# The experts' rows: low parts transposed by DMA, high parts by TensorE

**Profiler page.** One profiled execution on the slowest core, in us unless ns is written; L12 is line 12 of the kernel. 1 busy time (PEld: TensorE's weight loads), 2 busy tenths in 40 slices (PEclk: granted clock), 3 DMA queues, 4 the chain that ended last, 5 costly groups with the idle time before them and its releaser, 6 DMA issues. The chain is left out here.

```text
span 2160.1 us, 55717 instructions
## 1 busy us (share of the span) xinstructions
PE 1902.0 (88%) x20908; PEld 882.0 (41%) x20909; DVE 1652.1 (76%) x2076; ACT 1555.3 (72%) x3228; POOL 659.4 (31%) x963
## 2 busy tenths in 40 slices
PE   5886599999999999999999999999999799999940
PEld 3553133333333333333333333333332488888840
DVE  6666989899899998999988998889895234444447
ACT  4664088888888888888888888888888555555520
POOL 4222011122423333253232333432323133333320
PEclk9998599999999999999999999999999999999975
DMA  5775235331330312313223132230301345555549
GB/s 168 238 237 141 45 124 156 115 70 32 73 78 27 77 37 66 77 37 73 37 68 73 37 82 42 68 75 25 80 29 49 125 144 163 180 165 178 175 139 352
DMA packets 153830, 224.50 MB, mean 104 GB/s; under 512 B 22017, under 2 KB 108302, under 8 KB 153616
## 3 DMA queue, kind: packets, MB, share of 16 engines
q1 hardware_dynamic: 126928, 160.57, 29.0%
q0 software_dynamic: 13056, 33.65, 4.4%
q10 hardware_dynamic: 13632, 27.34, 3.3%
HBM read 125.39 MB, written 97.66 MB: 103 GB/s over the span
## 5 line engine op out<-in xcount | busy, mean ns | idle before, releaser
L1022 ACT ACTIVATE prob<-pS 128x512 f32<-128x512 f32 (+3 forms) x2560 | 1204.5, 535 | 202.9 <-PE pS L1079 167.7
L950 DVE TENSOR_REDUCE part_max<-pM 128x2 f32<-128x1024 f32 (+1 forms) x1024 | 1161.6, 1187 | 111.6 <-PE pM L1051 97.3
L1100 PE MATMUL pO<-prob,v_op 128*32 128x256 f32 (+1 forms) x9216 | 711.2, 380 | 26.8 <-ACT oT_sb L999 26.6
L1079 PE MATMUL pS<-q_op,k_op 50*128 50x512 f16 (+3 forms) x2560 | 523.5, 356 | 38.7 <-ACT prob L1022 38.5
L1051 PE MATMUL pM<-k_op,q_op 48*128 48x512 f16 (+3 forms) x2560 | 482.7, 354 | 41.0 <-DVE part_max L950 27.8
L1079 PEld LDWEIGHTS pS<-q_op,k_op 50*128 50x128 f16 x2560 | 148.1, 93 | 539.0 <-ACT prob L1022 484.3
L903 POOL TENSOR_SCALAR_AFFINE_SELECT prob<-prob 128x512 f32<-128x512 f32 x256 | 162.6, 635 | 645.0 <-ACT prob L1022 635.4
L1100 PEld LDWEIGHTS pO<-prob,v_op 128*32 128x32 f32 x9216 | 183.9, 108 | 337.6 <-issue 169.2
L1555 PE MATMUL pGU<-xgT,v_low 128*128 128x256 f16 x1728 | 202.9, 275 | 2.5 <-ACT xgT L1466 2.4
L1555 PEld LDWEIGHTS pGU<-xgT,v_low 128*128 x1728 | 169.1, 98 | 32.8 <-issue 4.2
L1051 PEld LDWEIGHTS pM<-k_op,q_op 48*128 48x128 f16 x2560 | 131.7, 95 | 75.9 <-DVE part_max L950 52.0
(11 more groups left out here) (166 smaller groups left out, 1342.8 us busy)
## 6 DMA issues: line engine op xcount, KB each, us to landing
slot_d<-clear ACTq DMA_DIRECT2D x36, 514.0 KB, 3.5
split_d<-parts SPq DMA_DIRECT2D x64, 256.0 KB, 2.5
rows<-xn_d SPq DMA_DIRECT2D x64, 256.0 KB, 3.3
ys<-y_d SPq DMA_DIRECT2D x32, 512.0 KB, 10.9
q_op<-split_d SPq DMA_DIRECT2D x96, 128.0 KB, 4.5
k_op<-split_d SPq DMA_DIRECT2D x96, 128.0 KB, 7.6
rows<-slot_d SPq DMA_DIRECT2D x36, 257.0 KB, 2.7
xg<-slot_d SPq DMA_DIRECT2D x36, 257.0 KB, 2.7
```

What stands on the lines that cost most here:

```text
L950: nc.vector.tensor_reduce(part_max[c % 2][:, :, pairs[0], qt % QT, slot], pM[bank][:, :, 0:w], AX.X, ALU.max).then_inc(bank_read[bank], 1)
L1022: nc.scalar.activation(prob[s % RING][:, h, w0:CH], pS[score_bank(GH * s + h)][:, w0:CH], ACT.Exp, scale=kappa).then_inc(exp_done, 1)
L1079: nc.tensor.matmul(pS[score_bank(GH * s + h)][:, w0:CH], k_op[u][rows, i, kt * P:(kt + 1) * P], q_op[u][rows, i, c * CH + w0:(c + 1) * CH] ...
L1100: last = nc.tensor.matmul(pO[h * VW:(h + 1) * VW, w0:w1], v_op[u][:, kt, h, :], prob[s % RING][:, h, w0:w1], start=kt == 0 and x == 0, sto ...
```

**Old kernel.**

- median of 3 runs: 2165.08 us (2163.48 to 2167.54)
- the profiled execution's own time: 2161.97 us
- its span: 2160.1 us
- TensorE busy over the span: 1902.0 us (88%)
- VectorE busy: 1652.1 us (76%)
- ScalarE busy: 1555.3 us (72%)
- first transposes of the expert stage: at 1697.65 us
- mean DMA rate over the span: 104 GB/s

**Computes.**

```python
xn = _layernorm(x, axis=-1)
# each token goes to its two best experts (top_k of the softmax of xn @ gate_w.T)
gate_up = jnp.einsum('th,ehq->teq', hidden, gate_up_proj)
gate, up = jnp.split(gate_up, 2, axis=-1)
expert_outputs = jnp.einsum('teq,eqh->teh', jax.nn.silu(gate) * up, down_proj)
out = jnp.sum(expert_outputs * routed[:, :, None], axis=1)
x = x + attention + out
```

**Change tried.** A slot's row gets eight extra words instead of one, so that it is 1056 bytes long; the token's number stands in the first of them. Partition p of a tile now holds the slots p and 128 + p, not 2p and 2p + 1. Beside the plain load of the whole rows, SyncE issues two transposing transfers for each tile, which read 128 columns of the low parts of 256 rows each from DRAM and write them transposed to `lowT`, one buffer for each of the eight tiles in flight. TensorE transposes the high parts alone.

```diff
-ROW = D + 1
+ROW = D + 8
...
-    return slot_d.rearrange("(n p h) w -> n p h w", p=P, h=HALVES)[bass.ds(n, 1)].squeeze(0)
+    return slot_d.rearrange("(n h p) w -> n p h w", p=P, h=HALVES)[bass.ds(n, 1)].squeeze(0)
+
+
+def load_low(eng, slot_d, n, to, loaded):
+
+    tile = slot_d[bass.ds(n * TS, TS), :].bitcast(F16)
+    for c in range(KC):
+        at = D + c * P
+        eng.dma_start(to[:, c, :], tile[:, at:at + P], transpose=True).then_inc(loaded, 16)
...
+            for of in rows.of:
+                nc.gpsimd.memset(of[:, :, D:ROW], 0.0)
...
-        xgT = [sb(f"xgT{u}", [P, 2, KC, TS], F16) for u in range(2)]
+        xgT = [sb(f"xgT{u}", [P, KC, TS], F16) for u in range(2)]
+        lowT = [sb(f"lowT{r}", [P, KC, TS], F16) for r in range(XG)]
...
-            for r in range(rows.COUNT, XG):
-                load_rows(r, r)
             sp.dma_start(sums[:, :], sums_d.rearrange("h (a t) -> (h a) t", a=P // HEADS)).then_inc(sums_loaded, 16)
+            for r in range(XG):
+                if r >= rows.COUNT:
+                    load_rows(r, r)
+                load_low(sp, slot_d, r, lowT[r], low_loaded[r])
...
                     load_rows(n + XG, r)
+                    sp.wait_ge(gu_done, n + 1)
+                    load_low(sp, slot_d, n + XG, lowT[r], low_loaded[r])
...
-                nc.scalar.activation(xgT[u][:, :, :, :], pXT[:, :, :, :], ACT.Copy).then_inc(xT_copied, 1)
+                nc.scalar.activation(xgT[u][:, :, :], pXT[:, :, :], ACT.Copy).then_inc(xT_copied, 1)
...
-                for part in range(2):
-                    for c in range(KC):
-                        for h in range(HALVES):
-                            last = nc.tensor.transpose(pXT[:, part, c, h * P:(h + 1) * P],
-                                                       xg[r][:, h, 0:D].bitcast(F16)[:, part * D + c * P:part * D + (c + 1) * P], ident_h[:, :])
+                for c in range(KC):
+                    for h in range(HALVES):
+                        last = nc.tensor.transpose(pXT[:, c, h * P:(h + 1) * P],
+                                                   xg[r][:, h, 0:D].bitcast(F16)[:, c * P:(c + 1) * P], ident_h[:, :])
...
                     pe.wait_ge(xT_copied, n + 1)
+                    pe.wait_ge(low_loaded[r], 16 * KC * (k + 1))
...
-                                                    xgT[u][:, x, c, :], start=c == 0 and (w, x) == TERM[0],
+                                                    (lowT[r] if x else xgT[u])[:, c, :], start=c == 0 and (w, x) == TERM[0],
```

More of the change, by code:

```diff
@@ L866, in place @@
                     wait_alone(pool, rows.loaded[q], 16 * (tile // rows.COUNT + 1), passed)
-                    nc.gpsimd.tensor_copy(rows.of[q][:, :, D:ROW].bitcast(I32), tokens[:, tile, :].unsqueeze(2)).then_inc(row_named, 1)
+                    nc.gpsimd.tensor_copy(rows.of[q][:, :, D:D + 1].bitcast(I32), tokens[:, tile, :].unsqueeze(2)).then_inc(row_named, 1)
                     wait_alone(pool, row_named, tile + 1, passed)
@@ L1143, in _, with route @@
                     values(GROUPS - 1, 1, GROUPS // 2 - 1, s, x)
-def route(nc, logits, weights, slots, tokens, ends, clear, ops, split_d, ident, w_largest, ffn):
+def route(nc, logits, weights, slots, tokens, ends, clear, rows, ops, split_d, ident, w_largest, ffn):
     NT = TOK // P
@@ L1362, in experts @@
         pP = [ctx.enter_context(nc.psum_tensor(f"pP{u}", [P, 512], F32)) for u in range(2)]
-        pXT = ctx.enter_context(nc.psum_tensor("pXT", [P, 2, KC, TS], F16))
+        pXT = ctx.enter_context(nc.psum_tensor("pXT", [P, KC, TS], F16))
         pGU = [ctx.enter_context(nc.psum_tensor(f"pGU{u}", [P, 2, FC, TS], F32)) for u in range(2)]
@@ L1367, in experts @@
         EARLIER = [16 * GROUPS] * rows.COUNT + [0] * (XG - rows.COUNT)
+        low_loaded = [sem(f"low_loaded{r}") for r in range(XG)]
         scattered = [sem(f"scattered{r}") for r in range(YR)]
@@ L1539, in transpose_x, with gate_up @@
                     pe.wait_ge(xT_copied, n)
-                for part in range(2):
-                    for c in range(KC):
-                        for h in range(HALVES):
-                            last = nc.tensor.transpose(pXT[:, part, c, h * P:(h + 1) * P],
-                                                       xg[r][:, h, 0:D].bitcast(F16)[:, part * D + c * P:part * D + (c + 1) * P], ident_h[:, :])
+                for c in range(KC):
+                    for h in range(HALVES):
+                        last = nc.tensor.transpose(pXT[:, c, h * P:(h + 1) * P],
+                                                   xg[r][:, h, 0:D].bitcast(F16)[:, c * P:(c + 1) * P], ident_h[:, :])
                 last.then_inc(xT_done, 1)
-            def gate_up(n, u, e, side):
+            def gate_up(n, r, k, u, e, side):
                 if side == 0:
                     pe.wait_ge(xT_copied, n + 1)
+                    pe.wait_ge(low_loaded[r], 16 * KC * (k + 1))
                     if not below(n, 2):
@@ L1590, in step @@
                 e = expert_of(n)
-                gate_up(n, u, e, 0)
-                gate_up(n, u, e, 1)
+                gate_up(n, r, k, u, e, 0)
+                gate_up(n, r, k, u, e, 1)
                 if not last_ones(n, 1):
@@ L1697, in program @@
                 layernorm_qkv(nc, x, w_qkv, gate_w, gate_up, down, xn_d, split_d, v_all, logits, ident, ident_h, ops, stage, w_largest)
-                route(nc, logits, weights, slots, tokens, ends, clear, ops, split_d, ident, w_largest, ffn)
+                route(nc, logits, weights, slots, tokens, ends, clear, rows, ops, split_d, ident, w_largest, ffn)
             attention(nc, ops, split_d, v_all, o_d, sums_d, slots, tokens, slot_d, clear, rows, xn_d, ends, tile_expert,
```

**Forecast.** The prediction took TensorE to bound the loop over the 72 slot tiles. Its sum was 2165 - 22 (transposes removed) + 3 (start) = 2146 us; it stated 2147 us, range 2138 to 2230.

**Effect.** Change in run time: +0.8%.

| | before | after |
|---|---|---|
| median | 2164.72 us (8 runs, 2162.47 to 2167.54) | 2181.77 us (8 runs, 2178.69 to 2185.76) |
| span of the profiled execution | 2160.1 us | 2177.0 us |
| TensorE busy over the span | 1902.0 us | 1895.4 us |
| DMA packets, mean rate | 153830, 104 GB/s | 204517, 108 GB/s |

The ratio is 1.008, with a 95% interval of 1.0069 to 1.0091: the kernel became slower by 17 us. The spans of the profiled executions differ by 16.9 us.

The account below looks back on a forecast made before the run.

Parts of the forecast that it names:

- TensorE sets the pace, so what leaves its stream shortens the loop as long as the DMA engines can carry the rest: Loop over 72 slot tiles: TensorE busy 295.3 of 300 us, DMA engines 0.53 to 0.56, so removed transposes shorten it.
- The transfers are issued some seven tiles ahead, so their latency is hidden except at the start: Added transposing transfers in the loop: no latency cost, except at tile 0, whose low part can't be fetched before the stage.
- Four transposes take 0.31 us of a tile: TensorE's stream in each tile: four of eight transposes removed at 76 ns each, 22 us over 72 tiles.
- 128 KB cost 0.44 us of a tile's DMA time, at the rate of a plain copy: Two added 64 KB transfers per tile, priced at 300 GB/s, against 2.5 us of DMA idle time in a 5.3 us tile.
- The strongest way to the other side, that the DMA engines become the limit: Loop: transposing at nine times copy time makes a tile 6.8 us, kernel about 2270 us; "a large chance", slower overall 0.37.
- 3 us at the start: Start of the expert stage: waiting for tile 0's low part, one landing of 2.7 us and a little more.

**Why the prediction was wrong.**

The forecast was 2147 us (its own sum gives 2146), faster than before; the kernel takes 2181.77 us, 17 us more than before. That is inside the stated range of 2138 to 2230 us, but on the other side.

**The main cause.** The transposing transfers are issued by SyncE ahead of other loads in the same queue, and make them late. SyncE needs 1.15 us to issue one of them and 0.33 to 0.4 us for a plain load of a tile's rows. In the loop, the load of an attention block (the operands of the output projection for four tiles) stands behind two of them, and TensorE waits for it in one step of four: four tiles take 21.5 us and not 4 x 5.02 = 20.1 us. At the start, 16 of them stand ahead of the ninth tile's rows, which are issued 7.4 us later and land 12.0 instead of 7.6 us after that; its step takes 13.8 us and not 4.8 us. With the same transfers, and the block's loads moved ahead of the fourth tile's loads in the loop, the kernel took 2156.18 us; with the order at the start changed too, 2151.96 us. Without the transfers it took 2147.43 us. Thus 29.8 us of the 34 us that the transfers cost are a matter of order (27.4 of 30.6 us between the profiled executions).

**TensorE sets the pace, so what leaves its stream shortens the loop as long as the DMA engines can carry the rest: this step failed.** The engines' idle share was its only condition, and there was a second one: the chain from one block to the next, through a scatter's landing, SyncE's issues and the block's landing. In the kernel before it had a reserve of two parts, as a block landed 0.8 us before VectorE multiplied it and the product lay ready for 3.2 us before TensorE read it. The shorter TensorE stream took about 1 us of that: with the transfers left out, 0.2 and 2.8 us remained, TensorE waited for no block in the steady loop, and the kernel took 2147.43 us. The same bytes in plain transfers took nearly all of it (0.1 and 0.5 us remained), and the kernel took 2148.93 us. Transposing ones took all of it and 1.4 us more. A busy share of 100% says which chain is the longest, not by how much.

**The transfers are issued some seven tiles ahead, so their latency is hidden except at the start: true of their own landing, and the wrong question.** In the loop, TensorE never waited for a transposed tile. What counted was the time for which issuing them holds the queue for what stands behind, which the forecast didn't price. The same bytes brought by plain transfers, in the same places, gave 2148.93 us, with the block's loads issued 1.8 us earlier. Of these, 1.4 us are the time of issuing the pair. Another 0.5 us lie between a scatter's issue and the row load that waits for its landing; the scatters' median was 3.1 us beside plain transfers and 4.6 to 5.0 us beside transposing ones.

**Four transposes take 0.31 us of a tile: too large.** It came from a group's busy time divided by its count, and that holds the end of the last transpose, which overlaps the matmul behind it. From start to start, eight transposes took 0.45 us, so four are 0.22 us. A kernel without the transposing transfers, with the low parts left out, took 2147.43 us: 15.9 us of gain, and not 22. That kernel waits 3.2 us at the start for something of its own, so the gain may be some 2 us more. The forecast of 2147 us is close to this time, but it was the forecast for the kernel with the transfers.

**128 KB cost 0.44 us of a tile's DMA time, at the rate of a plain copy: too small, the engines' busy time grew by 1.56 us.** At the same pace of 5.02 us a tile, the engines were busy 0.88 of the time with the transposing transfers and 0.57 without. The transfers' own packets took 0.89 us of this, 131072 bytes at 147 GB/s; 0.40 us more went to the scatters' packets, which took longer beside them. The Trainium skill ("DMA: Bandwidth & Descriptors", section "Latency and other measured facts") gives 261 GB/s for transposing transfers with a non-contiguous middle dimension, measured on one kernel; for these transfers the measurement decides. With plain ones of the same bytes the share was 0.74, which is 0.17 x 5.02 = 0.85 us.

**The strongest way to the other side, that the DMA engines become the limit: not what happened in the loop.** Their idle 2.5 us in a tile were enough for 1.56 us. With the block's loads moved ahead, TensorE ran for 200 us without a gap while they were busy 0.88 of the time. At the start they may have played a part: from 1720 to 1740 us their share was 0.97, and the ninth tile's rows took 4.4 us longer to land. The forecast was right to fear this direction, but the main mechanism was another.

**3 us at the start: of the right size for what it named.** TensorE waited 5.1 us for the first transposed tile, where it had waited 1.2 us for ScalarE's copy. The forecast did not look further along SyncE's stream, where the ninth tile's step lost 9.0 us.

The profiled executions add up, by the starts of VectorE's gate multiplication: the changed kernel is 1.9 us ahead at the eighth tile (it was 2.8 us ahead at the first, from the stage before), loses 9.0 us in the ninth tile's step, wins 1.7 us in the seven steps behind it, loses 7.8 us in the next 52 tiles and 3.6 us in the last four, where VectorE waits 5.8 us and TensorE 2.6 us for the last block. Together these are 16.8 us; the spans differ by 16.9 us.

**What to carry to other kernels.**

Before work is moved to a DMA queue, write down what else that queue issues, in its order, and how long before its use each load lands; a new transfer costs the loads behind it its time of issue, and a transposing one held the queue three times as long as a plain one. Count the slack up to the engine that sets the pace: here 0.8 us before VectorE and 3.2 us behind it, used up by two transposing transfers in the queue although the DMA engines had idle time. Where a load's buffer is free earlier than those of the loads ahead of it, put it ahead of them: "Issue the DMA early, do compute, wait on its semaphore late", as the Trainium skill has it ("DMA: Bandwidth & Descriptors", section "Rules for kernel authors"); here the order in the loop alone was worth 25.6 us in the changed kernel and nothing in the one before.

**What the runs showed of the hardware.**

- Issuing a transposing transfer of 64 KB held SyncE for 1.10 us at the least, 1.15 us in the median and 3.50 us at the most; a plain one of 264 KB held it for 0.39 us.
- The 256 byte packets of the transposing transfers took 0.178 of the engines' time at 5.02 us a tile, 131072 bytes in 0.89 us or 147 GB/s. As plain transfers they took 0.128, 0.64 us or 204 GB/s. The hardware queue before moved 300 GB/s over its larger pieces.
- GpSimd's scatters landed 4.6 to 5.0 us after their issue beside transposing transfers, 3.2 to 3.3 us in the kernel before and 3.1 us beside plain transfers of the same bytes. Their 4096 byte packets took 239 ns on average from 1800 to 2000 us in the changed kernel, and 176 ns beside plain transfers.
- The plain row loads landed after 3.1 to 3.2 us beside transposing transfers and 3.0 to 3.3 us beside plain ones, so transposing made no difference to them.
- After a wait of 7.4 us TensorE's granted clock was 0.51 from 1745 to 1749 us (the lower level, 1.2 GHz), where it had been 1.00, and a group of twelve matmuls took 2.74 instead of 1.48 us.
